# Four scatter groups moved from the propagation into the attention stage, counts on 25 partitions, weights scaled by ScalarE

## The diff under test

Four scatter groups (66 to 69) are issued by GpSimd in `attn` after the loop over the slots; `fin0` issues 70 to 79 instead of 66 to 75, and `prop` 80 to 103 instead of 76 to 103. In `begin` the comparison and the sum that give `need` run on 25 partitions with 104 elements each instead of one partition with 2600, and stand, interleaved with the split of the edge weights, behind the last quad of rows. In `fin2` the five scalings of the last layer's weights run on ScalarE after the first quad's normalisation instead of on VectorE after the second quad's statistics.

```diff
--- before.py
+++ after.py
@@ -42,7 +42,9 @@
 EPS = 1.0e-5
 RING = 4
 FIRST_FILLS, FILLS = 6, TN + 1
-BESIDE_GATHERS, BESIDE_FINISH = 66, 10
+BESIDE_GATHERS, BESIDE_DRAIN, BESIDE_FINISH = 66, 4, 10
+BEFORE_FINISH = BESIDE_GATHERS + BESIDE_DRAIN
+BEFORE_STEPS = BEFORE_FINISH + BESIDE_FINISH
 STEPS = 10
 ALPHA = 0.1
 S = 4
@@ -116,10 +118,11 @@
         end = s.sb("end", [1, 1], BF16)
         iota_i = s.sb("iota_i", [P, P], I32)
         pid_i = s.sb("pid_i", [P, 1], I32)
-        group_bases = s.sb("group_bases", [1, NG], I32)
-        block_ends = s.sb("block_ends", [1, TN], I32)
-        below = s.sb("below", [1, TN, NG])
-        need_f = s.sb("need_f", [1, TN])
+        group_bases = s.sb("group_bases", [TN, NG], I32)
+        block_ends = s.sb("block_ends", [TN, 1], I32)
+        ends_f = s.sb("ends_f", [TN, 1])
+        below = s.sb("below", [TN, NG])
+        need_f = s.sb("need_f", [TN, 1])
 
         Q, two = 4, range(2)
         QUADS, tiles = TX // Q, range(Q)
@@ -160,7 +163,7 @@
             sp.dma_start(c.crossing[:], d.crossing.rearrange("(p o) -> p o", o=1)).then_inc(loaded, 16)
             sp.dma_start(cross_row[:], bc(d.crossing, 0, NG)).then_inc(loaded, 16)
             sp.dma_start(late_cross[:], d.crossing[EARLY:NG].rearrange("(p o) -> p o", o=1)).then_inc(loaded, 16)
-            sp.dma_start(group_bases[:], d.group_bases).then_inc(loaded, 16)
+            sp.dma_start(group_bases[:], bc(d.group_bases[0, :], 0, TN)).then_inc(loaded, 16)
             sp.wait_ge(zeroed, 2)
             sp.dma_start(d.brk[EP:EP + 1].rearrange("(p r) -> p r", p=1), end[:]).then_inc(kept, 16)
             fill_unit(sp, d, c, 0, 2)
@@ -252,7 +255,7 @@
             nc.gpsimd.affine_select(out=c.lower[:], in_=c.lower[:], compare_op=ALU.is_ge, fill=0.0,
                                     base=0, pattern=[[-1, P]], channel_multiplier=1).then_inc(made, 1)
             nc.gpsimd.iota(grow[:], pattern=[[1, NG], [0, G]], base=NC, channel_multiplier=0).then_inc(iotas, 1)
-            nc.gpsimd.iota(block_ends[:], pattern=[[P, TN]], base=P, channel_multiplier=0).then_inc(iotas, 1)
+            nc.gpsimd.iota(block_ends[:], pattern=[[0, 1]], base=P, channel_multiplier=P).then_inc(iotas, 1)
             nc.gpsimd.iota(trash_i[:], pattern=[[P, T * S]], base=TRASH, channel_multiplier=1).then_inc(iotas, 1)
             nc.gpsimd.memset(c.acc[:], 0.0).then_inc(cleaned, 1)
             nc.gpsimd.memset(c.den[:], 0.0).then_inc(cleaned, 1)
@@ -330,15 +333,16 @@
             chain(*[nc.vector.tensor_scalar(tile, tile, 1.0, MASK, ALU.subtract, ALU.mult) for tile in flat[0:2]])
             out(4)
 
-            for k in range(3):
-                chain(nc.vector.tensor_copy(c.w_parts[:, :, k], w[:]))
-                if k < 2:
-                    chain(nc.vector.tensor_tensor(w[:], w[:], c.w_parts[:, :, k], ALU.subtract))
             out(5)
-            chain(nc.vector.tensor_tensor(below[:], bc(group_bases[:], 1, TN), bc(block_ends[:], 2, NG), ALU.is_lt))
             out(6)
-            chain(nc.vector.tensor_reduce(need_f[:], below[:], AX, ALU.add))
-            chain(nc.vector.tensor_copy(c.need[:], need_f[:]))
+            chain(nc.vector.tensor_copy(ends_f[:], block_ends[:]), nc.vector.tensor_copy(c.w_parts[:, :, 0], w[:]))
+            chain(nc.vector.tensor_scalar(below[:], group_bases[:], ends_f[:], None, ALU.is_lt),
+                  nc.vector.tensor_tensor(w[:], w[:], c.w_parts[:, :, 0], ALU.subtract))
+            chain(nc.vector.tensor_reduce(need_f[:], below[:], AX, ALU.add),
+                  nc.vector.tensor_copy(c.w_parts[:, :, 1], w[:]))
+            chain(nc.vector.tensor_copy(c.need[:], need_f[:]),
+                  nc.vector.tensor_tensor(w[:], w[:], c.w_parts[:, :, 1], ALU.subtract))
+            chain(nc.vector.tensor_copy(c.w_parts[:, :, 2], w[:]))
 
 
 FILL_RING, FILL_PARTS = 4, 4
@@ -388,7 +392,7 @@
     def clear(c):
         return [nc.gpsimd.tensor_copy(heads[:, 0:D], c.ident[:]), nc.gpsimd.memset(heads[:, D:], 0.0)]
 
-    table.clear, table.ready = clear, lambda chain: None
+    table.clear, table.ready = clear, lambda: []
     return table
 
 
@@ -409,11 +413,11 @@
     def clear(c):
         return [nc.gpsimd.memset(w[:], 0.0), nc.gpsimd.memset(v2[:], 0.0)]
 
-    def ready(chain):
-        chain(nc.vector.tensor_scalar(w[:, 0:U], w[:, 0:U], scale[0], None, ALU.mult),
-              nc.vector.tensor_scalar(w[:, U:D].rearrange("p (w i) -> p i w", i=3), v2[:], scale[2], None, ALU.mult),
-              nc.vector.tensor_scalar(sU, sU, scale[1], None, ALU.mult),
-              *[nc.vector.tensor_scalar(sV[:, n], sV[:, n], scale[3 + n], None, ALU.mult) for n in range(2)])
+    def ready():
+        return [nc.scalar.mul(w[:, 0:U], w[:, 0:U], scale[0]),
+                nc.scalar.mul(w[:, U:D].rearrange("p (w i) -> p i w", i=3), v2[:], scale[2]),
+                nc.scalar.mul(sU, sU, scale[1]),
+                *[nc.scalar.mul(sV[:, n], sV[:, n], scale[3 + n]) for n in range(2)]]
 
     table.clear, table.ready = clear, ready
     return table
@@ -574,7 +578,7 @@
                     return
                 a, z = quads[q]
                 if q == 0:
-                    pe.wait_ge(weights, 1)
+                    pe.wait_ge(loaded, 16 * len(table.loads))
                 else:
                     pe.wait_ge(ht_ready, q)
                 pe.wait_ge(xt_ready, q + 1)
@@ -585,8 +589,8 @@
                 if not 0 <= q < QUADS:
                     return
                 a, z = quads[q]
-                if q == 0:
-                    pe.wait_ge(weights, 1)
+                if q == 0 and table.hidden is None:
+                    pe.wait_ge(weights, 5)
                 pe.wait_ge(xt_ready if table.hidden is None else ht_ready, q + 1)
                 for t in range(z - a):
                     if q and t % 2 == 0:
@@ -662,6 +666,10 @@
                     root(i, 0)
                     apply(i - 2, 1)
                     apply(i, 0)
+                    if i == 0:
+                        act.wait_ge(loaded, 16 * len(table.loads))
+                        for instruction in table.ready():
+                            instruction.then_inc(weights, 1)
                     root(i - 1, 1)
                 elif table:
                     root(i, 0)
@@ -753,10 +761,6 @@
                 if table and not inner:
                     even_rows(i - 3)
                 take(i)
-                if table and i == 1:
-                    dve.wait_ge(loaded, 16 * len(table.loads))
-                    table.ready(chain)
-                    dve.sem_inc(weights, 1)
                 if inner:
                     scales(i - 2, 1)
                 scales(i, 0)
@@ -974,6 +978,9 @@
                         pool.wait_ge(sums, part + 1)
                     scatter_half(pool, d, c, part, half)
                     issued += 1
+            for part in range(BESIDE_GATHERS, BEFORE_FINISH) if scatter else ():
+                for half in two:
+                    scatter_half(pool, d, c, part, half)
 
         @block.scalar
         def _(act):
@@ -1443,7 +1450,7 @@
             for k in range(SLOTS):
                 sp.sem_inc(used[k], 1)
             for k in range(TAIL):
-                sp.wait_ge(c.landed, sp.value_load(c.need[0:1, k:k + 1], min_val=1, max_val=NG))
+                sp.wait_ge(c.landed, sp.value_load(c.need[k:k + 1, 0:1], min_val=1, max_val=NG))
                 if k < FIRST_KEEP:
                     load_parts(kept[k], k, kept_in[k])
                 else:
@@ -1834,7 +1841,7 @@
         c.halves = s.sb("halves", [NG, 2], I32)
         c.late_halves = s.sb("late_halves", [NG - EARLY, 2], I32)
         c.crossing = s.sb("crossing", [NG, 1], I32)
-        c.need = s.sb("need", [1, TN], I32)
+        c.need = s.sb("need", [TN, 1], I32)
         c.ident = s.sb("ident", [P, P])
         c.lower = s.sb("lower", [P, P])
         c.iota = s.sb("iota", [P, P])
@@ -1851,8 +1858,8 @@
                 begin(nc, d, c)
                 stream_softmax(nc, d, c, "attn", 8, d.q_rows, d.kv_rows, D, True)
             settle(nc, d, c, "fin0", S, divide=(0.0, 8, "(d h)"),
-                   scatters=range(BESIDE_GATHERS, BESIDE_GATHERS + BESIDE_FINISH))
-            propagate(nc, d, c, range(BESIDE_GATHERS + BESIDE_FINISH, NG))
+                   scatters=range(BEFORE_FINISH, BEFORE_STEPS))
+            propagate(nc, d, c, range(BEFORE_STEPS, NG))
         settle(nc, d, c, "fin1", 1, make_table=gat_table, clean=[c.acc[:, 1:S, :], c.den[:]],
                clean_late=[c.acc[:, 0, :]])
         stream_softmax(nc, d, c, "gat", 4, d.dst_rows, d.xw_rows, 0, False)
```

## What the kernel has to compute

```python
def reference(x, src, dst, edge_attr_9, edge_weight, ...):
    edge_index = jnp.stack([src, dst])
    # attention with 8 heads: softmax over the edges of a destination
    x = _layernorm(x + _L0_gnn_ref(x, src, dst, ...), axis=-1)
    # ten steps of h = 0.9 * A @ h + 0.1 * x, A the weighted adjacency matrix
    x = _layernorm(x + _L1_gnn_ref(x, edge_index, edge_weight), axis=-1)
    # attention with 4 heads, its own layer norm inside
    x = _layernorm(x + _L2_gnn_ref(x, edge_index, edge_weight, ...), axis=-1)
    # tensor product of node and edge features with weights w0 to w4, summed by destination
    x = _layernorm(x + _L3_gnn_ref(x, edge_index, edge_attr_9, ...), axis=-1)
    return x

def body(_, h):
    return (1.0 - ALPHA) * _spmm(edge_index, edge_vals, h, N_NODES) + ALPHA * x
```

## Where the time went without the edit

| | before |
|---|---|
| median of 3 runs | 3741.29 us (3739.74 to 3743.16) |
| profiled execution | 3739.99 us, span 3738.3 us |
| PE busy | 3099.0 us (83%) |
| PEld busy | 2155.7 us (58%) |
| DVE busy | 1987.2 us (53%) |
| ACT busy | 1130.6 us (30%) |
| POOL busy | 1714.0 us (46%) |
| DMA | 618.47 MB, mean 165 GB/s |

### Profiler output for the unedited kernel

The page is one execution under the profiler, slowest core; times in us unless marked ns, Lnnn a source line. Parts: engine busy times, 40 slices in busy tenths (PEclk is TensorE's granted clock), DMA queues, the critical chain, the costliest instruction groups (busy, mean ns, idle before and its releaser), DMA issues. The chain is left out here.

```text
span 3738.3 us, 65236 instructions
## 1 busy us (share of the span) xinstructions
PE 3099.0 (83%) x17339; PEld 2155.7 (58%) x17339; DVE 1987.2 (53%) x6087; ACT 1130.6 (30%) x3628; POOL 1714.0 (46%) x1717
## 2 busy tenths in 40 slices
PE   5677777777669799999999999976677765999997
PEld 3566666666555355555555555544555543988887
DVE  5889999999830000000000000027999987777776
ACT  2334343343310000000000000037888864333333
POOL 3557777777577100000000000026777754777774
PEclk7766666666679899999999999997887777999999
DMA  9974444444248675575566558544333322555553
GB/s 312 347 235 114 119 117 115 120 114 120 61 146 283 229 279 182 197 290 194 194 243 244 183 204 293 182 145 104 76 76 77 77 55 99 137 138 138 140 137 102
DMA packets 300014, 618.47 MB, mean 165 GB/s; under 512 B 112824, under 2 KB 197614, under 8 KB 277691
## 3 DMA queue, kind: packets, MB, share of 16 engines
q1 hardware_dynamic: 206051, 415.99, 32.9%
q0 software_dynamic: 80480, 166.61, 16.7%
q10 hardware_dynamic: 13408, 35.06, 2.5%
HBM read 557.59 MB, written 59.88 MB: 165 GB/s over the span
## 5 line engine op out<-in xcount | busy, mean ns | idle before, releaser
L1541 PE MATMUL prop_p_h<-prop_ring,all_acc 128*128 128x448 f32 (+1 forms) x2534 | 962.4, 540 | 13.6 <-DMA prop_ring<-scratch_A 13.6
L1541 PEld LDWEIGHTS prop_p_h<-prop_ring,all_acc 128*128 128x128 f32 x2534 | 480.3, 191 | 476.8 <-issue 461.8
L1595 DVE SCALAR_TENSOR_TENSOR all_acc<-prop_p_h,all_acc 128x448 f32<-128x448 f32 (+1 forms) x70 | 43.0, 621 | 1164.2 <-PE prop_p_h L1541 1159.8
L389 POOL COPY fin_w_row<-all_ident 128x128 f32<-128x128 f32 x1 | 0.3, 288 | 1213.3 <-POOLq L66 1213.3
L1760 PE MATMUL tp_p_sum<-tp_pick,tp_msg 128*128 128x128 f32 x4160 | 491.6, 278 | 66.5 <-DVE tp_msg L1715 66.4
L1760 PEld LDWEIGHTS tp_p_sum<-tp_pick,tp_msg 128*128 128x128 f32 x4160 | 474.2, 193 | 84.3 <-issue 72.6
L965 POOL DMA_INDIRECT attn_gat<-scratch_kv_rows,all_index x416 | 412.1, 991 | 216.4 <-issue 166.5
L831 POOL DMA_INDIRECT scratch_A<-matrix_add,matrix_to x416 | 408.0, 981 | 172.8 <-issue 122.1
L1664 POOL DMA_INDIRECT tp_gat<-scratch_tp_rows,all_index x416 | 417.1, 1003 | 143.7 <-issue 101.8
L965 POOL DMA_INDIRECT gat_gat<-scratch_xw_rows,all_index x416 | 407.0, 978 | 147.2 <-issue 127.7
L1626 ACT COPY all_acc<-prop_p_t 128x512 f32<-128x512 f32 (+1 forms) x70 | 37.8, 540 | 1349.0 <-PE prop_p_t L1509 1349.0
(11 more groups left out here) (254 smaller groups left out, 4874.7 us busy)
## 6 DMA issues: line engine op xcount, KB each, us to landing
prop_ring<-scratch_A SPq DMA_DIRECT2D x162, 1600.0 KB, 8.0
scratch_A<-fill_zeros ACTq DMA_DIRECT2D x20, 1600.0 KB
prop_ring<-scratch_A SPq DMA_DIRECT2D x76, 400.0 KB, 5.8
attn_win<-scratch_q_rows SPq DMA_DIRECT2D x416, 64.0 KB
attn_key_row<-scratch_key SPq DMA_DIRECT2D x104, 256.0 KB, 4.1
scratch_A<-fill_zeros SPq DMA_DIRECT2D x5, 1600.0 KB
attn_gat<-scratch_kv_rows,all_index POOLq DMA_INDIRECT x416
scratch_A<-matrix_add,matrix_to POOLq DMA_INDIRECT x416
```

The costliest lines, as they stand in the source:

```text
L1541: last = nc.tensor.matmul(p_chunk[n], h[:, k, :], rows[:, a:z], start=k == 0, stop=ends)
L1595: nc.vector.scalar_tensor_tensor(ht[:, a:z], p_chunk[n], 1.0 - ALPHA, x01[:, a:z], ALU.mult, ALU.add).then_inc(evacuated, 1)
```

## Forecast, written ahead of the run

The prediction took GpSimd's issue of scatters to bound the propagation's first step. It summed 20 us there and 2.5 us in the last layer's preparation to 22.5 us, giving 3719 us, between 3713 and 3727 us.

## Timing with the edit

Run time stayed within half a per cent, down by 0.25%.

| | before | changed |
|---|---|---|
| median in the comparison | 3743.23 us (3739.73 to 3748.81, 18 runs) | 3733.60 us (3725.96 to 3745.21, 18 runs) |
| ratio to before | | 0.9975, 95% interval 0.9968 to 0.9982 |
| profiled execution | 3739.99 us, span 3738.3 us | 3730.85 us, span 3729.1 us |

The kernel became 0.25% faster, 9.6 us by the medians, where 22 us were predicted. The single runs of the two overlap, but the interval of the ratio stays clear of 1. The two profiled executions differ by 9.2 us of span, so their rows can be set beside each other.

The account below looks back on a forecast made before the run.

Parts of the forecast that it names:

- Both late blocks come 20 us earlier: Propagation's first step: both loads come 20 us earlier, so TensorE's waits for the last two ring blocks go, 13.6 us.
- Both blocks then run at the full clock, 4.9 us: Propagation's first step: the last two ring blocks run at the pace of the 17, 15.36 to 10.5 us, 4.9 less.
- 1.5 us from the matmuls behind the blocks: Propagation's first step: TensorE's matmuls behind the last two ring blocks run somewhat faster, an estimated 1.5 us.
- The 16 scatters fit into GpSimd's idle time: Attention's end: the four moved groups, about 20.4 us, fit into GpSimd's idle 24.38 us; the propagation starts when it did.
- 2.5 us in the last layer's preparation: Last layer's preparation: VectorE gives up 3.8 us of scalings to a ScalarE gap; 2.5 us counted, GpSimd's work slowing some.
- Nothing in the opening stage: Opening stage: no gain; last rows start when a store has landed, and the weights' split replaces the shortened counts behind them.
- 20 us forecast around the scatters: Propagation's first step: 18.5 us from the last two blocks' waits and pace plus 1.5 us from later matmuls, 20 us.

## Looking back

### Why the forecast had the way right and the size twice too large

**The main cause.** Four scatter groups fewer in the propagation took away one wait of TensorE and not the other. The wait before the last row block, which landed groups had set, fell from 6.74 to 0.74 us; the wait before the last but one stayed, 6.86 and 6.80 us, because its load was slow by itself. The first step got 7.6 us shorter (190.1 to 182.5 us by the traces) where 20 us were forecast: the waits for row blocks fell from 13.6 to 9.2 us, the last two blocks ran 2.9 us faster, the matmuls behind them took 0.9 us less, and the wait for the second step's first block was 0.6 us longer. With the scatters' part undone and the rest kept, the first step took 191.4 us and the kernel 0.9990 of the time before, against 0.9975 with it. That is a gain of some 0.15%, near 6 us, which agrees with 7.6 us in the first step less some 2 us at the attention's end; the two intervals, 0.9980 to 0.9999 and 0.9968 to 0.9982, just overlap. By the traces the scalings on ScalarE make up most of the rest.

**"Both late blocks come 20 us earlier": this step failed.** The prediction took the two waits of TensorE, 6.86 and 6.74 us, to be of one kind; both rows name the same DMA. They were not. The load of the last block was held 16.2 us by groups not yet landed. The load of the last but one was not: it was issued at 1205.5 us, when TensorE had finished the block three ahead of it and so freed one of the three ring buffers, and with the change again only when that block was done, at 1209.2 us. TensorE began the block 17.3 and 17.2 us after the issue, and its wait stayed as it was. In the kernel before, with one 1.2 MB load ahead of that block cut, the block's wait fell to 2.3 us and the last block's rose to 11.2 us, the kernel's time staying within its interval of 1 (0.9993): only the landing counted there. SyncE's own waits in the trace of before, which the prediction doesn't use, have the difference: two waits for landed groups, 18.7 us together, one of them 16.2 us. The landing itself came 15.1 us earlier, not 20.4: from the end of the last scatter's issue to the next load behind all landed groups it was 8.0 us before and 11.6 us after.

**What the last but one block waits for.** In the changed kernel its load took 10.6 us, with single packets of up to 4.8 us, and it was the end of the scatters that made it slow. With the last four groups left out it loaded in 5.8 us instead, TensorE's last two waits were 2.1 and 0.5 us, and the ratio to before was 0.9957. With no scatters in the stage it loaded in 5.4 us and the ratio was 0.9958. Neither moving the gather of the crossing nodes' rows (12.3 us) nor moving both 1.2 MB transfers of crossing rows behind it (11.8 us) made it load faster. Yet it isn't any scatter in flight that does this: ten loads in the middle of the step (blocks 8 to 17) took 5.6 to 6.4 us each with scatters issued all the while, and 4.9 to 6.3 us with none in the stage. What differs at the end of the scatters isn't settled. The DMA engines were busy then but moved little: from 1209 to 1224 us their busy share was 0.87 to 1.22 at 185 to 286 GB/s, against 306 to 313 GB/s with the last four groups left out. The scatters write 4 bytes at a time. The Trainium skill, "DMA: Bandwidth & Descriptors", section "Specifications", says that the engines read, modify and write below 512 bytes; no run here shows whether that is the reason.

A smaller part is the 1.2 MB load of crossing rows ahead of it, which held its first packet back (4.7 us from issue to packet, 1.1 us with that load cut to 2 rows). With that load cut or moved behind, TensorE's last two waits were 3.7 and 2.0 us together instead of 7.5 us, but the kernel's time (0.9968 and 0.9966) can't be told from the change's.

That the wait came out the same before and after, 6.86 and 6.80 us, is chance: the causes differ. Before, the block's load took 11.5 us with no packet over 0.4 us, behind the same 1.2 MB load and beside the gather of 96 rows, 1.2 MB as well. The change moved that gather some 20 us ahead, and the slow stretch at the end of the scatters took its place. That the gather slowed the load in the kernel before is read from the trace; no run took it away there.

**"Both blocks then run at the full clock, 4.9 us": 2.9 us came.** The last block took 5.51 instead of 7.43 us, near the 5.25 us forecast. The last but one still stood behind an idle time of 6.8 us, in which the granted clock had gone to the lower level (0.50 of full speed from 1224 to 1229 us, that is 1.2 GHz), and took 6.99 us. A new wait of 1.62 us, three blocks ahead of it, cost something too; that block's load began while the gather of 96 crossing rows, issued 19 us earlier than before, was being carried out. With that gather moved away there was no such wait, in one execution.

**"1.5 us from the matmuls behind the blocks": 0.9 us.** Their stretch shrank from 16.1 to 15.2 us. That is a wait of 0.95 us for VectorE that went away; their pace of 1.71 us a pair was the same in both traces.

**"The 16 scatters fit into GpSimd's idle time": right for their issue, wrong for the stage's end.** They ended at 1025.0 us, ahead of VectorE's last work at 1026.7 us, but GpSimd needs longer from its last scatter to the next stage than VectorE does from its last work: 5.77 us here, 4.80 us at the end of the stage behind. So it ended the attention, and the next stage began 3.36 us after VectorE's last work instead of 1.32 us; with the four groups moved back it was 1.32 us again. The price is 2 us; the prediction compared 20.4 us with 24.38 us and left out this tail.

**"2.5 us in the last layer's preparation": right, 3.0 us** until the first table rows and 3.4 us until the last ones. VectorE no longer has the 3.8 us of scalings, and ScalarE did them in a gap. With the scatters moved back, the opening stage and these scalings alone gave 0.9990 (0.9980 to 0.9999), and in that execution the stretch from GpSimd's clear of the weights was 3.4 us shorter to the first table rows but only 1.0 us to the last ones (69.7 us; 70.7 us before, 67.3 us in the changed kernel). So 3 us are what one pair of traces shows, and the time doesn't settle their size.

**"Nothing in the opening stage": right.** What was shortened became a longer wait for the store, 4.00 instead of 1.32 us, and from the last rows to the attention it was 7.05 us in both. The attention began 0.95 us later in the profiled execution of the changed kernel, but that can't be told from chance: eight profiled executions with the changed opening stage began it at 63.75 to 66.10 us, two with that of before at 63.53 and 65.08 us.

In sum: of 20 us forecast around the scatters, the traces show 7.6 us in the first step less some 2 us at the attention's end; the preparation gave about what was forecast.

### What to carry to other kernels

When two waits name the same transfer, look in the issuing queue for what held each issue: a landing, a free buffer, or nothing but the transfer itself; only the first kind moves with the scatters. When a wait for a landing goes, the load that stands next sets the time, so before the whole lead is counted as won, look up how long each late load takes by itself, here 10.6 us against some 6 us for those ahead of it. A wait of the same length before and after a change need not have the same cause: compare the packets. Work given to an engine in the last microseconds of a stage has to end earlier than the others' by that engine's own tail to the next stage, here some 5 us for GpSimd after a scatter against 1.3 us for VectorE.

### What the runs showed of the hardware

- In the changed kernel and the four variants of it that keep all scatters, the block load of 1.6 MB that ran just after the last scatters were issued took 10.3 to 12.6 us, with single packets of 3200 bytes of up to 4.8 to 7.4 us, where 126 ns is the median in most loads. It took 5.8 us with the last 16 scatters left out and 5.4 us with none in the stage. GpSimd's queue carried only some 320 packets of 4 and 32 bytes from 1205 to 1232 us in the changed kernel. Loads beside earlier scatters took 5.6 to 6.4 us. Why is open.
- In the kernel before, the last block's packets were through in 5.4 us beside the last scatters, but TensorE began the block 4.2 us after the last of them (1233.3 to 1237.4 us).
- Beside a gather of 1.2 MB issued by GpSimd a block load took 6.8 to 9.7 us in the changed kernel and its variants, and 11.5 us in the kernel before, with no packet over 2 us.
- A busy share near 1 of the DMA engines doesn't tell what they move: 185 to 286 GB/s stood beside shares of 0.87 to 1.22, and 306 to 313 GB/s beside 0.97 to 1.11.
